# Sending the rows of negated maxima to the attention stacks from ScalarE's DMA queue instead of SyncE's

**Profiler page.** The page is one execution under the profiler, slowest core; times in us unless marked ns, Lnnn a source line. Parts: engine busy times, 40 slices in busy tenths (PEclk is TensorE's granted clock), DMA queues, the critical chain, the costliest instruction groups (busy, mean ns, idle before and its releaser), DMA issues.

```text
span 368.2 us, 6373 instructions
## 1 busy us (share of the span) xinstructions
PE 332.0 (90%) x2271; PEld 250.8 (68%) x2271; DVE 241.7 (66%) x594; ACT 160.6 (44%) x273; POOL 166.6 (45%) x239
## 2 busy tenths in 40 slices
PE   7988229999999999988999999999999999999980
PEld 4973126667676676575787787877878878788760
DVE  4548205877877878738547666576978866667864
ACT  2750014555555565565443534435344353443420
POOL 4920504344456454562632635337455262532733
PEclk9996556999999999999999999999999999999995
DMA  7989880224033030000000000000000000000000
GB/s 201 298 138 320 294 154 2 51 41 91 15 76 88 8 86 6 1 5 3 0 2 0 2 0 0 2 1 2 28 1 2 29 3 0 2 0 0 2 29 28
DMA packets 19837, 18.52 MB, mean 50 GB/s; under 512 B 2414, under 2 KB 16658, under 8 KB 19742
## 3 DMA queue, kind: packets, MB, share of 16 engines
q1 hardware_dynamic: 19372, 17.92, 18.7%
q10 hardware_dynamic: 434, 0.20, 0.2%
HBM read 10.51 MB, written 7.60 MB: 49 GB/s over the span
## 4 chain that ended last, share of the span: by engine, by line
PE 76%; DMA 7%; DVE 7%; issue 3%; SPq 3%; ACT 1%; POOLq 0%; POOL 0%; DVEq 0%; ACTq 0%
PE banks L1164 26%; PE banks L1198 14%; PE banks L1286 6%; PE banks L1095 5%; DMA qk_rows<-qk_parts 5%; PE banks L1122 4%; PE banks L1093 4%; PE banks L1104 3%; DMA q_st<-m_rows 3%; SPq L395 3%; PE banks L1108 2%; PE banks L1147 2%; PE banks L1126 2%; DVE m_neg L751 2%; PE banks L1045 1%
## 5 line engine op out<-in xcount | busy, mean ns | idle before, releaser
L1164 PE MATMUL banks<-f_hi,up_gate 128*128 128x512 f32 x256 | 99.4, 423 | 0.0
L751 DVE TENSOR_REDUCE m_neg<-banks 128x2 f32<-128x512 f32 (+1 forms) x96 | 65.0, 687 | 39.8 <-PE banks L1095 38.8
L541 POOL TENSOR_TENSOR silu_w<-silu,wb_sb 128x512 f32<-128x512 f32 x48 | 61.5, 1289 | 42.9 <-ACT silu L673 42.9
L587 ACT ACTIVATE probs<-banks 128x1024 f32<-128x1024 f32 x64 | 48.4, 808 | 47.0 <-PE banks L1104 47.0
L1164 PEld LDWEIGHTS banks<-f_hi,up_gate 128*128 128x128 f32 x256 | 48.1, 188 | 18.7 <-issue 9.9
L930 DVE SCALAR_TENSOR_TENSOR hid_w<-banks,b_cols,silu_w 128x512 f32<-128x512 f32 x48 | 35.9, 748 | 31.1 <-PE banks L1164 18.5
L673 ACT ACTIVATE silu<-banks,gate_b 128x512 f32<-128x512 f32 x64 | 44.0, 687 | 21.6 <-PE banks L1164 20.7
L1198 PEld LDWEIGHTS banks<-down_w,hid_w 128*128 128x128 f32 x384 | 50.1, 191 | 4.3 <-DVE hid_w L930 0.4
L1198 PE MATMUL banks<-down_w,hid_w 128*128 128x128 f32 x384 | 50.6, 275 | 0.2 <-DVE hid_w L930 0.2
L1095 PE MATMUL banks<-k_st,q_st 104*128 104x512 f32 x96 | 50.5, 566 | 0.0
L1164 PE MATMUL banks<-f_lo,up_gate 128*128 128x512 f32 x128 | 50.3, 393 | 0.0
(11 more groups left out here) (162 smaller groups left out, 505.3 us busy)
## 6 DMA issues: line engine op xcount, KB each, us to landing
q_st<-qk_rows SPq DMA_DIRECT2D x32, 96.0 KB
k_st<-qk_rows SPq DMA_DIRECT2D x32, 96.0 KB
qk_rows<-qk_parts SPq DMA_DIRECT2D x2, 1024.0 KB, 7.4
x_sb<-in_L_attn_x_dram SPq DMA_DIRECT2D x4, 256.0 KB, 4.2
qk_rows<-qk_parts SPq DMA_DIRECT2D x4, 256.0 KB, 8.2
qk_rows<-xb_sb SPq DMA_DIRECT2D x1, 1024.0 KB, 12.2
qk_rows<-x SPq DMA_DIRECT2D x1, 1024.0 KB, 11.5
out_dram<-xb_sb SPq DMA_DIRECT2D x4, 256.0 KB, 2.2
```

The source lines that it names most:

```text
L541: pool.tensor_tensor(silu_w[e % 2][:], silu[e % 2][:], wb_sb[e % 2][:], ALU.mult).then_inc(silu_w_done, 1)
L587: act.activation(probs[r][:, lo:lo + w], bank, ACT.Exp).then_inc(exp_done, 1)
L751: dve.tensor_reduce(dst, max_bank[k % 2].rearrange("p (h k) -> p h k", h=heads), AX.X, ALU.max, negate=True).then_inc(max_done, 1)
L1164: last = pe.matmul(bank, w, f[q][:], start=(k == 0), stop=(k == 2))
```

**Old kernel.**

| what | before |
|---|---|
| median time of 3 runs | 369.17 us |
| profiled execution, its time | 369.96 us |
| profiled execution, its span | 368.2 us |
| TensorE busy | 332.0 us, 90% of the span |
| VectorE busy | 241.7 us |
| ScalarE busy | 160.6 us |
| chain that ended last: PE, DMA, VectorE | 76%, 7%, 7% |
| of it the transfer from `m_rows` to `q_st` | 3% |

**Reference program.**

```python
scores = jnp.einsum('bhqd,bhkd->bhqk', q, k) / jnp.sqrt(jnp.float32(HD))
scores = scores - slopes[None, :, None, None] * positions[None, None, None, :]
scores = jnp.where(causal[None, None, :, :], scores, FORESIGHT)
attn = jax.nn.softmax(scores, axis=-1)
out = jnp.einsum('bhqk,bhkd->bhqd', attn, v)
...
x = _layernorm(x + _L0_attn_ref(x, ...), axis=-1)
x = _layernorm(x + _L0_ffn_ref(x, ...), axis=-1)
```

**Modification.** The function `m_rows_in` is gone from SyncE's program. The same four transfers, with the same semaphores, are issued by ScalarE right behind the copy that makes their source, for every batch. Nothing else moves: on SyncE, what stood behind `m_rows_in` now follows what stood ahead of it.

```diff
-            def m_rows_in(b):
-                sp.wait_ge(mT_copied, b + 1)
-                for u in range(U):
-                    sp.dma_start(q_st[b % NST][ROWS_MAX:ROWS_EXP, u, :].bitcast(F32),
-                                 m_rows[2 * HU * u:2 * HU * (u + 1), :].bitcast(F32)).then_inc(m_in[b % NST][u], 16)
...
             stacks_in(2)
-            m_rows_in(0)
...
             for b in range(B - 1):
-                m_rows_in(b + 1)
                 if b + NST < B:
...
                 act.copy(m_rows[:], mT_bank).then_inc(mT_copied, 1)
+                act.wait_ge(mT_copied, b + 1)
+                for u in range(U):
+                    act.dma_start(q_st[b % NST][ROWS_MAX:ROWS_EXP, u, :].bitcast(F32),
+                                  m_rows[2 * HU * u:2 * HU * (u + 1), :].bitcast(F32)).then_inc(m_in[b % NST][u], 16)
```

**After the run.** Change in run time: +0.61%.

The kernel after takes 371.27 us (median of 13 runs, 369.72 to 373.09) against 369.06 for the kernel before (13 runs, 367.68 to 370.61): a ratio of 1.0061, with an interval of 1.0038 to 1.0085. It is slower by about 2.2 us.

A forecast was written before the change was run, and what follows sets the result against it. It took TensorE's waits, at the start and at each later turn, to decide: 369.2 - 11.0 + 8.4 = 366.6 us, or 366.0 with a little of the delay absorbed; range 360.5 to 372.5.

The forecast's parts named there:

- The gain at the start: Ahead of the first exponentials, ScalarE issues the maxima's rows early; TensorE goes on at about 42 instead of 52.83: 10.5 us gained.
- expected to land 3.5 us after its issue: First batch's rows, issued by ScalarE at about 38.4 us, land some 3.5 us later through the same busy DMA engines.
- The expected 0.5 us from an earlier end of the low clock: TensorE's low clock in the stretch ahead of the first exponentials may end earlier, worth perhaps 0.5 us.
- The price of the seven turns: ScalarE's four issues delay two copies at each later turn; TensorE loses about 1.2 us, in seven turns 8.4 us.
- slack: At the turns, a little of the delay is absorbed, taking the sum from 366.6 to 366.0 us.
- the rows land as early as before: At the later turns the maxima's rows themselves land no later than before, though ScalarE issues them.
- counted all turns as equal: At every later turn of a batch TensorE loses the same, about 1.2 us, seven times.

**Why the prediction was wrong.**

The kernel became 2.2 us slower because issuing four transfers holds ScalarE for 2.63 us in every batch, ahead of two copies that TensorE waits for. With only the first batch's rows issued by ScalarE the kernel took 359.04 us, 9.7 less than before; with only the seven later batches' rows it took 381.93, 13.2 more. The prediction saw both effects and the sign of each. Its forecast of 366.0 us fell on the wrong side because the sum was a difference of two terms near 10 us, both sized in the change's favour, and a third term, the clock at the last turn (2.4 us), was not in it. A turn is the passage from one batch to the next; there are seven.

- **The gain at the start: right in kind, 10.5 us forecast, 9.05 by the trace.** Issued by ScalarE, the first batch's rows no longer stand behind the third stack (the operands of the third batch) in SyncE's queue, and the first exponentials start at 43.78 us instead of 52.83. With the first batch alone moved to ScalarE the kernel took 359.04 us against 368.73, 9.7 us less. The transfer was expected to land 3.5 us after its issue, a figure that no row supported; it landed 5.06 us after it, and TensorE went on at once (38.67 to 43.78). The signals that the transfers give to their semaphores as they land show what the own queue did: the third stack's last signal came at 52.59 us before and 52.34 after, while the first rows' last signal moved from 52.78, right behind the stack's, to 43.73. So the rows overtook the stack, and that is where the gain lies; that an issue 3.43 us earlier in SyncE's own queue would have gained less is not shown, as no run did it. The overtaking was not free: at a turn with no stack load beside it the same transfer lands 1.8 us after its issue. The Trainium skill, "DMA: Bandwidth & Descriptors", section "Queues, rings and completion order", says that each DMA engine goes round robin between the queues that it has work for; this trace agrees (5.1 us from issue to use, against 10.7 behind the stack).
- **The expected 0.5 us from an earlier end of the low clock can't be told apart from chance.** From the first exponentials to the second copy of maxima it took 14.29 us before and 12.26 after, but 14.33 in another run with the early start and 12.70 in one with the late start.
- **The price of the seven turns: right in kind, 8.4 us forecast less 0.6 for slack, 9.0 by the trace.** ScalarE issues four transfers of 0.63 us, 2.63 us in all, ahead of the two copies of products that TensorE waits for. The second of these ends 3.70 us behind the start of ScalarE's copy of the maxima instead of 2.28. Five turns, counted from one copy of the maxima to the next, grew by 1.3 us (14.5 to 15.8), the first by 0.9 (14.93 to 15.80), and at the last the transposes came 1.6 us later (3.76 us behind the copy instead of 2.19): 6.6 + 0.9 + 1.6 = 9.0. The forecast took a little back for slack; the middle turns show none, growing by 1.3 us where TensorE's transposes of the outputs, which need both copies, came 1.25 us later. With two of the four issues left to SyncE the turn was back at 14.5 us and the kernel took 360.68 us.
- **A side effect that the prediction denied, without a cost here.** It said that the rows land as early as before. By these signals they landed 3.0 to 3.8 us after the issue at the first five turns instead of 1.8, while SyncE, no longer held by them, loads a later stack at the same time. The turn from 135.10 to 150.90 us has no stack load beside it, its rows land after 1.8 us, and it is just as long (15.80 us). So the late rows are not what made the turns longer.
- **The missing term: 2.4 us at the last turn.** The prediction counted all turns as equal and put a fall of the clock at nothing. At the last one TensorE has no maxima of a next batch to compute, so it waits 2.07 us instead of about 1.1 (0.49 there before the change), and in the rows behind that wait the granted clock is 0.5 for some 6.5 us. With TensorE kept busy through that wait by ten matmuls on constants the clock stayed at 1.0 and the kernel took 368.75 us, 2.5 us less.

The sum by the trace: -9.05 + 9.0 + 2.4 = +2.4 us, against a measured difference of 2.2 (371.27 - 369.06). In the two profiled executions the difference is only 0.4 us, as the first batch also ran 2.0 us faster in the one after (12.26 us against 14.29, above); that is the variation from run to run told in the last section.

So the main cause is that ScalarE's own time for issuing, 2.63 us a batch, stands ahead of copies that TensorE waits for: with the later batches given back to SyncE and only the first left on ScalarE, the kernel took 359.04 us, 12.2 us less than with all on ScalarE. The only gain is the first batch's (9.7 us), and it is smaller. The Trainium skill, "DMA: Bandwidth & Descriptors", section "Issuing engines are not separate DMA queues", calls the time to start a transfer usually small beside the transfer; here it was what decided: 0.632 us for 8 KB that land 1.8 us after the issue, on an engine with work behind it.

**What to carry to other kernels.**

An issue of a transfer takes time on the engine that makes it (0.63 us here), and on a computing engine it delays all that stands behind it: look which of that is waited for, and how long the engine could issue for free. Here two issues per batch were nearly free, four cost 1.3 us. A transfer stuck behind a long queue is worth moving where the engine has nothing else to do, and there alone; "in every batch" gave away what the first batch won. Where a new wait falls on TensorE, look at what fills it at the ends of the loop too: the same delay was a plain 1.3 us in the middle and cost 2.4 us of low clock on top where the filling work had run out.

**What the runs showed of the hardware.**

- In two kernels the granted clock fell from 1.0 to 0.5 towards the end of a wait of TensorE of 2.07 us and came back nearly 7 us later (154.3 to 161.1 us in the kernel after, 164.0 to 170.8 with the later batches alone by ScalarE). At waits of 1.08 to 1.13 us at the turns before, it did not fall. With the wait filled the clock stayed at 1.0.
- When the low clock at the start of the attention ends varies from run to run. It fell near 38.2 us in the kernels before and after; it was back at 1.0 at about 62 us in the kernel before, at about 58 with the same late start in another run, at about 48 in the kernel after and at about 53 in another run with the early start. The same work took 12.1 to 14.3 us by it. This 2 us is about the difference between the profiled pair (0.4 us apart) and the medians (2.2 us apart): the profiled kernel before had a late end (mean granted clock 0.946, where 13 other runs of it had 0.946 to 0.960), the profiled kernel after an early one (0.964, where the median of its 13 runs was 0.960).
- SyncE and ScalarE issued two transfers each at the same moment, 87.31 us, in 1.32 and 1.33 us, half of what four take one engine (2.66 and 2.63). At three of the seven turns one of the two engines took 1.49 to 1.52 us, so issuing side by side was nearly free, not always quite.
- The same 8 KB transfer landed 1.8 us after its issue with no stack load beside it, 3.0 to 3.8 us with one from another queue at the same time, 5.1 us in a queue of its own beside the third stack's load, and 10.7 us behind that load in one queue.
